# Constants and weights prepared in an earlier stage, the routed gate and up products split in fp32r, and longer runs for the combine and pair reads

### What is the reference?

```python
def _L0_ffn_ref(x, phi, scale, w1, b1, w2, b2):        # layer 0, soft mixture: 32 experts of 32 slots
    xn = _l2norm(x, axis=2)
    phin = scale * _l2norm(phi, axis=0)
    logits = jnp.einsum('bld,des->bles', xn, phin)
    d_w = jax.nn.softmax(logits, axis=-1)
    c_w = jax.nn.softmax(logits.reshape(b, l, E * S), axis=-1)
    slots = jnp.einsum('bld,bles->besd', xn, d_w)
    h = jax.nn.gelu(jnp.einsum('besd,edh->besh', slots, w1) + b1[:, None, :], approximate=False)
    eo = jnp.einsum('besh,ehd->besd', h, w2) + b2[:, None, :]
    eo = eo.reshape(b, E * S, d)
    return jnp.einsum('bkd,blk->bld', eo, c_w)
...
def _swiglu(xf, wg, wu, wd):                           # layer 1, routed mixture: 8 experts, the best 2 of a token, and a shared one
    return jax.nn.silu(xf @ wg.T) * (xf @ wu.T) @ wd.T
```

### What was edited?

Constants and weights of a stage are loaded and prepared in a stage before it. The patch stage loads the images in whole rows on two queues, quantises them by colour, and also folds the batch norm and computes the norms of the router matrix; that matrix is scaled and split during spiking attention. During combine the constants of decay attention are loaded and folded, and its value gates are computed two batch rows at a time, with only the last pair left for the next stage; the routed experts' gate and up weights are kept with 128 and 64 rows instead of twice 96. The weights of the shared expert are turned at the start of the routed mixture. The combine weights and expert outputs are read with 1024 slots laid out as 8p+g instead of 128g+p, so that a partition reads one run; for that the transposes of the combine weights read every eighth column. The two outputs of each token are read back in runs of four tokens a partition, 96 and 6 partitions apart. In the routed tiles each of the two products (gate, up), before two accumulated matmuls in fp32, is five accumulated matmuls in fp32r over high and low parts of rows and weights; the parts of the weights are made by ScalarE and VectorE while the shared expert runs, the low part of the rows by VectorE in each tile.

```diff
+            ch.link(nc.vector.tensor_tensor(thr_c[:, :], prm_c[:, 0, :], prm_c[:, 3, :], ALU.subtract))
+            ch.link(nc.vector.tensor_tensor(thr_c[:, :], thr_c[:, :], inv_c[:, :], ALU.mult))
+            ch.link(nc.vector.tensor_tensor(thr_c[:, :], thr_c[:, :], prm_c[:, 2, :], ALU.add))
+            ch.link(nc.vector.tensor_scalar(thr_c[:, :], thr_c[:, :], -1.0, 2.0, ALU.mult, ALU.add))
+            nc.vector.tensor_tensor(thr_d[:, :, :], ident[0:DC, 0:DC].unsqueeze(1).to_broadcast([DC, 6, DC]),
+                                    thr_c[:, 2:8].unsqueeze(2).to_broadcast([DC, 6, DC]), ALU.mult)
+
+            dve.wait_ge(s["bias_in"], 16)
             for q in range(4):
                 dve.wait_ge(s["product"], q + 1)
                 nc.vector.scalar_tensor_tensor(emb[:, q, :], psum[0:100, 2 + q, 0:D], yscale[0:100, :],
                                                bias[0:100, :], ALU.mult, ALU.add).then_inc(s["scaled"], 1)
+
...
             for k in range(KC):
                 act.wait_ge(s["turned"], KC + k + 1)
                 nc.scalar.copy(imgT[:, k, :, :, :].rearrange("p b y x -> p (b y) x"),
                                turn_ps[k % 2][:, 0:400].rearrange("p (x a) -> p a x", x=5)).then_inc(s["evacuated"], 1)
-
-
-def spiking_attention(nc, t, psum):
+            act.wait_ge(s["norm2"], 1)
+            nc.scalar.activation(norm[:, :], norm[:, :], ACT.Sqrt).then_inc(s["norm_root"], 1)
...
 
             factor(0)
             factor(1)
+            pool.dma_start(t["x2_dram"].rearrange("b n d -> (b n d)")[0:SLOTS].rearrange("(g p) -> p g", p=128), pre.norm[:, :],
+                           allow_slow_non_contiguous=True).then_inc(s["norm_out"], 16)
+            pool.wait_ge(s["norm_out"], 16)
+            pool.dma_start(phi_norm[:, :], row_bc(t["x2_dram"].rearrange("b n d -> (b n d)")[0:SLOTS], 128)).then_inc(s["norm_in"], 16)
+            pool.wait_ge(s["norm_in"], 16)
+            nc.gpsimd.tensor_tensor(phi[:, :, :], phi[:, :, :], phi_norm[:, :].unsqueeze(1).to_broadcast([128, 2, SLOTS]),
+                                    ALU.mult).then_inc(s["phi_scaled"], 1)
...
@@ -348,24 +444,8 @@
             ch = Chain(dve, s["chain"], s["passed"])
             nc.vector.memset(h[:, :, 2, :], 0.0).then_inc(s["cleared"], 1)
             nc.vector.memset(hr[:, :, 2, :], 0.0).then_inc(s["cleared"], 1)
-            nc.vector.memset(ones[:, :], 1.0).then_inc(s["ones_ready"], 1)
-            dve.wait_ge(s["consts_in"], 8 * 16)
-
-            nc.vector.tensor_scalar(prm_c[:, 4, :], prm_c[:, 4, :], LN_EPS, None, ALU.add).then_inc(s["var_ready"], 1)
-            dve.wait_ge(s["root"], 1)
-            ch.link(nc.vector.reciprocal(inv_c[:, :], prm_c[:, 4, :]))
-            ch.link(nc.vector.tensor_tensor(inv_c[:, :], inv_c[:, :], prm_c[:, 1, :], ALU.mult))
-            ch.link(nc.vector.tensor_tensor(thr_c[:, :], prm_c[:, 0, :], prm_c[:, 3, :], ALU.subtract))
-            ch.link(nc.vector.tensor_tensor(thr_c[:, :], thr_c[:, :], inv_c[:, :], ALU.mult))
-            ch.link(nc.vector.tensor_tensor(thr_c[:, :], thr_c[:, :], prm_c[:, 2, :], ALU.add))
-            ch.link(nc.vector.tensor_scalar(thr_c[:, :], thr_c[:, :], -1.0, 2.0, ALU.mult, ALU.add))
-            nc.vector.tensor_tensor(thr_d[:, :, :], ident[0:DC, 0:DC].unsqueeze(1).to_broadcast([DC, 6, DC]),
...
             make_xs(TURNS - 1)
+            dve.wait_ge(s["phi_hi"], 1)
+            nc.vector.tensor_tensor(phins[:, 1, :], phi[:, 0, :], phins[:, 0, :].bitcast(FP32), ALU.subtract).then_inc(s["phi_rest"], 1)
+            nc.vector.tensor_tensor(phins[64:128, 2, :], phi[64:128, 1, :], phins[64:128, 2, :].bitcast(FP32),
+                                    ALU.subtract).then_inc(s["phi_rest"], 1)
             residual(TURNS - 1, 1, TURNS // 2 - 1)
...
+            nc.scalar.copy(phins[:, 0:3:2, :], phi[:, :, :]).then_inc(s["phi_hi"], 1)
...
+def by_partition(t):
+
+    return t["cwT_dram"].rearrange("b g p n -> b (g p n)").rearrange("b (p g n) -> b p g n", p=128, g=NG)
...
-                        sp.dma_start(t["cwT_dram"][GROUP * q + r, :, :, 0:NPATCH].rearrange("g p n -> p g n"),
+                        sp.dma_start(by_partition(t)[GROUP * q + r, :, :, 0:NPATCH],
                                      cwT[:, u, :, 32 * r:32 * r + NPATCH]).then_inc(stored[u], 16)
                 else:
-                    sp.dma_start(t["cwT_dram"][b, :, :, NPATCH:N].rearrange("g p n -> p g n"), cwT[:, u, :, :]).then_inc(stored[u], 16)
+                    sp.dma_start(by_partition(t)[b, :, :, NPATCH:N], cwT[:, u, :, :]).then_inc(stored[u], 16)
...
-
-            nc.vector.tensor_scalar(nrm, psum[:, 0:2, :].rearrange("p a b -> p (a b)"), 1e-24, None, ALU.max).then_inc(s["norm2"], 1)
-            dve.wait_ge(s["root"], 1)
-            ch.link(nc.vector.reciprocal(nrm, nrm))
-            ch.link(nc.vector.tensor_scalar(nrm, nrm, scale[:, :], None, ALU.mult))
-            ch.link(nc.vector.tensor_tensor(phin[:, :, :], phin[:, :, :], nrm.unsqueeze(1).to_broadcast([128, 2, SLOTS]), ALU.mult))
-            nc.vector.tensor_copy(phins[:, 0:3:2, :], phin[:, :, :]).then_inc(s["phin_hi"], 1)
-            dve.wait_ge(s["phin_hi"], 1)
-            nc.vector.tensor_tensor(phins[:, 1, :], phin[:, 0, :], phins[:, 0, :].bitcast(FP32), ALU.subtract).then_inc(s["phin_ready"], 1)
-            nc.vector.tensor_tensor(phins[64:128, 2, :], phin[64:128, 1, :], phins[64:128, 2, :].bitcast(FP32),
...
-                                             e[:, T % 2, 128 * g:128 * g + 128], ident[:, :])
+                                             e[:, T % 2, g:SLOTS:NG], ident[:, :])
...
+def first_layer(nc, t, psum):
 
     with nc.sbuf_tensor("slotsT", [128, 2, E0, B, S0], FP32) as slotsT:
-        dispatch(nc, t, psum, slotsT)
+        with ExitStack() as ctx:
+            room = slotsT[:, :, :, :, :].rearrange("p c e b s -> p (c e b s)")
+            pre = prepared(nc, ctx, room)
+            patches(nc, t, psum, pre, room)
+            spiking_attention(nc, t, psum, pre)
+            dispatch(nc, t, psum, slotsT, pre)
...
         @block.sync
         def _(sp):
             def load(b, u):
-                sp.dma_start(cw[:, u, :, :], t["cwT_dram"][b, :, :, :].rearrange("g p n -> p g n")).then_inc(s_in[u], 16)
-                sp.dma_start(eo[:, u, :, :], t["eo_dram"][b, :, :].rearrange("(g p) d -> p g d", p=128)).then_inc(s_in[u], 16)
+                sp.dma_start(cw[:, u, :, :].rearrange("p g n -> p (g n)"), by_partition(t)[b, :, :, :].rearrange("p g n -> p (g n)")).then_inc(s_in[u], 16)
+                sp.dma_start(eo[:, u, :, :].rearrange("p g d -> p (g d)"), t["eo_dram"][b, :, :].rearrange("(p g) d -> p (g d)", g=NG)).then_inc(s_in[u], 16)
...
+                if gates:
+                    gch.base, gch.n = SETUP + (k - 1) * ALL, 0
+                    dve.wait_ge(s["th_ready"], b - 1)
+                    gate_arguments(nc, gch, tc, th, k - 1, s["arg_ready"], k)
                 dve.wait_ge(s["lth_ready"], b + 1)
...
             def copy_gu(e, n):
                 act.wait_ge(s["wt_ps"], 3 * e + n + 2)
-                nc.scalar.copy(wguT[:, bass.ds(e, 1), n, :, :].rearrange("p x c f -> p (x c) f"), psum[0:DC, 6:8, 0:F1]).then_inc(s["wt_out"], 1)
+                act.wait_ge(kept[n], 48 * e)
+                nc.scalar.copy(stage_T[:, n, 0, :], psum[:, 6, 0:F1])
+                nc.scalar.copy(stage_T[0:64, n, 1, :], psum[0:64, 7, 0:F1]).then_inc(s["wt_out"], 1)
+                act.wait_ge(s["wt_out"], 3 * e + n + 2)
+                act.dma_start(wgu[:, bass.ds(e, 1), n, 0, :].rearrange("p x f -> p (x f)").bitcast(FP32), stage_T[:, n, 0, :]).then_inc(kept[n], 16)
+                for half in range(2):
+                    act.dma_start(wgu[64 * half:64 * half + 64, bass.ds(e, 1), n, 1, :].rearrange("p x f -> p (x f)").bitcast(FP32),
+                                  stage_T[0:64, n, 1, :]).then_inc(kept[n], 16)
...
+            nc.scalar.activation(tc.ln[:, :], tc.rate[:, :], ACT.Ln).then_inc(s["ln_ready"], 1)
...
+def gate_arguments(nc, ch, tc, th, pair, arg_ready, done):
+
     PI = 3.141592653589793
-    def sb(name, shape, dt=FP32):
-        return ctx.enter_context(nc.sbuf_tensor("gat_" + name, shape, dt))
-
-    hd = sb("hd", [128, HEADS])
-    temp = sb("temp", [128, 1])
-    pos = sb("pos", [128, 2])
...
-                nc.vector.tensor_tensor(cosw[:, tile, :, :], cosw[:, tile, :, :], nw[:, :, :], ALU.mult)
-                st = nc.vector.tensor_tensor(sinw[:, tile, :, :], sinw[:, tile, :, :], nwx[:, :, :], ALU.mult)
-            st.then_inc(s["tables_ready"], 1)
-            dve.wait_ge(s["tables_ready"], 1)
+            gate_arguments(nc, gch, tc, th, B // 2 - 1, s["arg_ready"], 1)
+            dve.wait_ge(s["arg_th"], 1)
+            gate_results(nc, gch, tc, vgate, B // 2 - 1, s["gate_ready"], 1)
...
-        cmp = sb("cmp", [TM, NT, E1, E1])
-        eq = sb("eq", [TM, NT, E1, E1])
+        cmp_ = sb("cmp", [128, NT, E1, E1])
+        eq_ = sb("eq", [128, NT, E1, E1])
```

(120 more changed lines are left out.)

551 lines of the change are left out of this document (285 added, 266 removed).

### What does the profiler show before the change?

The page is one execution under the profiler, slowest core; times in us unless marked ns, Lnnn a source line. Parts: engine busy times, 40 slices in busy tenths (PEclk is TensorE's granted clock), DMA queues, the critical chain, the costliest instruction groups (busy, mean ns, idle before and its releaser), DMA issues. The chain is left out here.

```text
span 2063.8 us, 26962 instructions
## 1 busy us (share of the span) xinstructions
PE 1726.0 (84%) x8490; PEld 1310.1 (63%) x8490; DVE 867.2 (42%) x1878; ACT 623.1 (30%) x1061; POOL 355.8 (17%) x534
## 2 busy tenths in 40 slices
PE   2994599996999999996888289999999857899990
PEld 2552334335999999996787257777777754666660
DVE  3573755532323232220333566766666335222222
ACT  1010244434444444440122234443434111122220
POOL 0110111110111111111100122222112004522220
PEclk9895789987999999998998668888987858999995
DMA  4122344424343434334885600000000001111113
GB/s 107 51 76 68 35 55 66 70 48 118 118 142 111 145 110 144 116 123 120 236 264 155 166 8 20 24 23 23 19 15 26 8 6 32 50 38 42 45 35 110
DMA packets 218059, 163.50 MB, mean 79 GB/s; under 512 B 52543, under 2 KB 205259, under 8 KB 217952
## 3 DMA queue, kind: packets, MB, share of 16 engines
q1 hardware_dynamic: 195004, 131.54, 25.2%
q0 software_dynamic: 11424, 20.23, 3.0%
q10 hardware_dynamic: 11556, 10.78, 1.6%
HBM read 112.92 MB, written 50.00 MB: 79 GB/s over the span
## 5 line engine op out<-in xcount | busy, mean ns | idle before, releaser
L1088 PE MATMUL banks<-exp_w,exp_hT 128*128 128x192 f32 x1536 | 254.6, 326 | 0.0
L1088 PEld LDWEIGHTS banks<-exp_w,exp_hT 128*128 128x128 f32 x1536 | 251.1, 190 | 2.4
L1076 PE MATMUL banks<-exp_sls,exp_w1s 128*128 128x512 f32 x960 | 232.1, 400 | 14.3 <-DVE exp_sls L1039 14.3
L1076 PEld LDWEIGHTS banks<-exp_sls,exp_w1s 128*128 128x128 f32 x960 | 182.7, 191 | 51.6 <-issue 15.0
L1025 ACT ACTIVATE exp_hT<-banks,exp_b1T 128x512 f32<-128x512 f32 x192 | 132.1, 688 | 260.9 <-PE banks L1076 260.9
L1035 DVE TENSOR_TENSOR exp_w1s<-exp_w,exp_w1s 128x768 fp32r<-128x768 f32 x32 | 30.7, 958 | 290.3 <-ACT exp_w1s L1015 290.3
L1001 POOL DMA_DIRECT2D eo_dram<-exp_eo x128 | 70.7, 553 | 434.8 <-DVE exp_eo L1049 424.2
L2704 PE MATMUL banks<-ff_wguT,moe_xsT 96*128 x368 | 132.7, 504 | 14.2 <-ACT moe_xsT L2593 14.0
L1301 PE MATMUL banks<-cmb_eo,cmb_cw 128*128 128x192 f32 x512 | 98.0, 343 | 19.0 <-DMA cmb_h<-h_dram 19.0
L2704 PEld LDWEIGHTS banks<-ff_wguT,moe_xsT 96*128 96x128 f32 x368 | 67.1, 192 | 62.6 <-issue 26.8
L2193 PE MATMUL banks<-dec_xrT,dec_w 96*128 96x153 f32 x512 | 96.6, 342 | 3.8 <-DVE dec_hid L1875 3.3
(11 more groups left out here) (381 smaller groups left out, 2893.8 us busy)
## 6 DMA issues: line engine op xcount, KB each, us to landing
exp_w<-in_L_ffn_w_dram SPq DMA_DIRECT2D x32, 576.0 KB, 4.3
exp_w<-in_L_ffn_w_dram SPq DMA_DIRECT2D x32, 384.0 KB, 6.1
exp_w<-in_L_ffn_w_dram SPq DMA_DIRECT2D x64, 192.0 KB, 6.7
eo_dram<-exp_eo POOLq DMA_DIRECT2D x128, 96.0 KB
cmb_eo<-eo_dram SPq DMA_DIRECT2D x16, 768.0 KB, 6.5
cmb_cw<-cwT_dram SPq DMA_DIRECT2D x16, 612.0 KB, 5.1
cwT_dram<-dsp_cwT SPq DMA_DIRECT2D x16, 512.0 KB, 5.0
cwT_dram<-dec_blank SPq DMA_DIRECT2D x1, 4508.0 KB, 20.0
```

Source lines behind the costliest of these rows:

```text
L1076: mm = nc.tensor.matmul(psum[:, j, :], w1s[:, wp, 128 * j:128 * j + 128], sls[:, xp, c, :], start=(n == 0), stop=(n == len(parts) - 1))
L1088: mm = nc.tensor.matmul(psum[:, 6 + n, a * D:a * D + D], hT[:, u, j, at:at + 128], w2[:, u, j, :], start=(j == 0), stop=(j == HJ - 1))
```

### How fast was the old version?

| | us |
|---|---|
| three timed runs | 2065.55, 2057.69, 2066.79 (median 2065.55) |
| the profiled execution, its own time | 2065.66 |
| its span in the profile | 2063.8 |

### What happened to the run time?

New time over old: 0.9575, so faster.

| | before | after |
|---|---|---|
| median, us | 2063.86 (4 runs, 2057.69 to 2066.79) | 1975.49 (4 runs, 1969.73 to 1980.76) |
| span of the profiled execution, us | 2063.8 | 1971.2 |

The changed kernel takes 0.9575 of the time of before, with a 95% interval of 0.9538 to 0.9612. It was forecast faster, 1959 us with a range of 1925 to 1995, and the measured time lies in it, 16 us above the point.

A forecast was written before the change was run, and what follows sets the result against it. TensorE was taken to bound the turns, with gains at empty starts and routed tiles. Terms -28 - 25 - 7 + 2 - 41 + 3 - 6 - 8 + 4 = -106 took 2065.5 to 1959.5 us; predicted 1959, range 1925 to 1995.

The forecast's parts named there:

- a doubling: Dispatch, in the strongest opposite case (2075 us): stepped reads double the transposes, +24 us; chance of slower 0.02.

### Why was the prediction right in direction and range, and where it was off?

**The main cause of the gain.** Three things take 116.8 us off: the empty starts of three stages are shorter by 62.7 us (8.8 + 29.2 + 24.7), the routed tiles by 37.6 us, the end by 16.5 us. Combine gives 27.8 us of it back. The other parts of the stages (+6.4, -9.4, -1.6, -2.9, +3.7, +0.2) add up to -3.6, and so the span of the profiled execution is 92.6 us shorter (the medians of the timed runs differ by 88.4). No run undid the starts or the split products by themselves: their shares are read from the same marks in the two traces, while the cost in combine and the gain at the end are also told by what was left out or undone.

**The starts.** Forecast: 28, 25 and 7 us off dispatch, decay attention and spiking attention, because TensorE was nearly idle while each stage prepared its constants. Measured: 29.2, 24.7 and 8.8. Right. In dispatch, loads, squares, a norm product, a reciprocal over 1,024 columns (6.55 us on VectorE) and the split into parts all stood ahead of the first product; now only the rows' own load and split do.

**The routed tiles.** Forecast: ten fp32r matmuls at 0.19 to 0.20 us each, 1.95 us for 2.84, hence 0.9 x 46 = 41 us. Measured: 2.01 us, and 220.4 - 182.8 = 37.6 us for the 46 tiles. Right. The period of a tile fell by the same 0.83 us, from 4.67 to 3.84. The low part of the rows, made by VectorE in each tile, did not hold TensorE back: the fp32r products of a tile run on without a gap. The 3 us allowed for splitting the weights beside the shared expert stand against 3.7 us for the whole stage from its start to the first tile.

**The step that failed: what the moved work costs where it goes.** Forecast: about 2 us in all the stages that take work over, and combine 6 us shorter by its long runs, since TensorE and its chain bound it. The second half was right: with the layout of the slots undone combine took 208.9 us for 201.7, so the long runs save 7.2. The first was wrong: against the 173.9 us of before, the work added to combine costs 208.9 - 173.9 = 35.0 us. The preparation of decay attention, 24.7 us shorter, was in part only moved from an empty stretch to a full one. And the copies of the routed weights are not moved work at all: the split of the routed products asks for the weights in that form, so they are a price of the 37.6 us there, and the prediction put nothing down for them in combine.

How it costs that much is shown by what was left out. Without the value gates combine was 6.2 us shorter, without the DMA copies of the routed weights 8.7, without both 24.8, at 176.9 us and, in most turns, the 9.2 us of before. Gates and copies stand in the odd turns only (batch rows 1, 3 and so on). There their costs add up: such a turn took 12.1 us, 10.7 with either one of the two left out, 9.2 with both. In the timeline of one odd turn of the changed kernel (start, us, engine, operation), cmb_xr is the scaled row, cmb_lth the tanh of its latent product, cmb_lat that product when done, and cmb_h the sum of the next row:

```profile
1001.14 0.55 DVE L1341 TENSOR_SCALAR cmb_xr<-cmb_y,cmb_r 128x192 f32<-128x192 f32 x2
1001.61 0.23 DVE L1573 TENSOR_TENSOR tc_z<-l_th 128x48 f32 x1
...
1003.92 0.51 ACTq L1374 DMA_DIRECT2D ff_wgu<-l_stage_T  x1
...
1004.54 1.19 ACTq L1376 DMA_DIRECT2D ff_wgu<-l_stage_T  x2
...
1005.22 0.21 DVE L1586 TENSOR_TENSOR tc_p<-tc_p,tc_z 128x48 f32<-128x48 f32 x1
...
1005.82 0.55 ACTq L1363 DMA_DIRECT2D cmb_stage_gu<-in_L_ffn_Wg_dram  x1
...
1006.48 0.30 ACT L1417 ACTIVATE cmb_lth<-banks 128x153 f32<-128x153 f32 x1 [2.67 <-issue]
...
1007.15 0.32 DVE L1352 SCALAR_TENSOR_TENSOR cmb_lat<-cmb_lth,banks 128x153 f32<-128x153 f32 x1 [1.72 <-ACT cmb_lth L1417]
...
1007.52 0.65 PE L1468 MATMUL banks<-cmb_wreso,cmb_lat 128*128 128x48 f32 x4 [0.93 <-DVE cmb_lat L1352]
...
1009.01 0.56 DVE L1317 TENSOR_TENSOR cmb_h<-banks,cmb_h 128x384 f32<-128x384 f32 x1 [0.77 <-DVE l_vgate L1595]
```

From cmb_xr to cmb_lat pass 6.0 us; in a turn of before they were 4.0:

```profile
1032.20 0.55 DVE L1236 TENSOR_SCALAR cmb_xr<-cmb_y,cmb_r 128x192 f32<-128x192 f32 x2
...
1036.23 0.32 DVE L1242 SCALAR_TENSOR_TENSOR cmb_lat<-cmb_lth,banks 128x153 f32<-128x153 f32 x1 [3.48 <-ACT cmb_lth L1281]
```

ScalarE reaches its tanh (cmb_lth) only at 1006.48 because it issues DMAs until 1006.37; VectorE is busy with the gates until 1005.4, and four more gate operations stand behind cmb_lat, ahead of the next row's sum. Without the gates cmb_lat still came 5.8 us after cmb_xr, but the next sum 0.6 us behind cmb_lat for 1.9. Without the copies it came 4.6 us after, right behind the gates, and the next sum 1.9 us behind it.

That the two looked cheap singly is a matter of the even turns. The eight of them took 82.5 us in the changed kernel, 84.5 without the gates, 84.5 without the copies and 75.2 without both. Without the gates VectorE waited there for the store of the row before, beside transfer engines 0.90 to 0.98 busy in six of the eight (10.5 us of such waits for 3.0). Without the copies the waits were 4.8 us, and three even turns of 10.6 to 12.2 us had a granted clock of 0.72 to 0.84, which in the changed kernel, too, went with turns of 10.8 us for 9.2. How much of the 84.5 us each of these makes stays open.

Of the copies, ScalarE's issuing and the bytes can be told apart in part. With the gates left out and the copies issued by GpSimd, the 15 turns from the first row's sum to the last took 155.4 us, against 158.8 with ScalarE issuing and 142.8 without copies. The odd turns fell from 74.3 to 64.2 us, so ScalarE's issuing costs them 10.1 (the 67.6 us without any copies hold two turns at a granted clock of 0.84). The even turns rose from 84.5 to 91.2: GpSimd's own small operation now came behind its issues (26.0 us of waits in the stage for 18.0), and the store of the row before still landed late (7.9 us of waits for 0.6). The difference of 3.4 us is thus no measure of what the issuing costs. With neither gates nor copies combine is still 3.0 us longer than before, although it has the long runs; the first row's sum comes 21.9 us into the stage for 18.1, and the rest was not parted.

**The end.** Forecast: 8 us off the 26.23 us of the read at the end, from longer runs. That read now took 17.09 us, 9.1 less, so the number came nearly true, but by luck, since the reason was another: with the row order of before and each transfer split into 96 and 6 partitions, the end took 28.7 us for 29.0 with the long runs, and the read 16.55. Transfers of 102 partitions kept 0.35 of the transfer engines busy over the end, at 124 GB/s, and 0.39 while the reads ran; the split ones 0.76, at 195, and 1.01 while the reads ran. The whole end is 16.5 us shorter, 45.5 to 29.0, because the stores of the result were split in the same way, for which nothing had been put down: from the landing of the last read to the end it took 16.2 us before and 7.8 now (ahead of the read the end lost 1.0). The Trainium skill, "DMA: Bandwidth & Descriptors", section "Why a DMA increments its semaphore by 16 and not by 1", says that a transfer uses the largest number of engines up to 16 that divides the slowest dimension of both its sides; that is 6 for 102 and 16 for 96. The trace agrees: 6 of 16 is 0.375, and 0.35 to 0.39 was measured.

**Dispatch.** Forecast: 4 us lost by the stepped transposes. The whole stage took 237.8 us with the steps and 236.9 without, but the same stage code took from 233.7 to 241.3 us in one profile or another, so a loss of 4 us can be neither read nor ruled out there. The transposes alone kept TensorE busy for 23.7 us with the steps and 22.6 without: 1.1 us, and far from a doubling. Dispatch after its start was 9.4 us shorter than before; 5.9 of these are busy time of TensorE in the same 616 records, at a granted clock of 0.92 for 0.90. What made the clock and the rest of it differ was not tried.

**Spiking attention.** After its start it took 6.4 us more. No cost of the change can be read from that. The whole stage took 150.2 us in the changed kernel's profile, and with the same code 143.2, 144.2, 144.7, 145.1, 155.2, 154.6 and 156.0 us in the other profiled runs of this study, at granted clocks of 0.80 and then 0.83, 0.86, 0.86, 0.81, 0.78, 0.78 and 0.80; before it took 152.6 at 0.87.

In sum: forecast -106, measured -92.6 in the profiled executions and -88.4 by the medians. Combine, with the added work in it, is 31.8 us above its forecast of -4 (-6 and +2); spiking attention after its start 6.4 and the routed tiles 3.4. Against that, the end is 8.5 us below its forecast of -8, dispatch after its start 13.4, the starts 2.7 and the other parts 3.6.

### What carries over to other kernels?

Work moved out of an empty start is gained there almost in full, but its price must be read in the stage that takes it: not by the engines' idle share (VectorE was busy 58 of 174 us in combine) but by where in each turn's chain the new operations and DMA issues stand. Test such additions together as well as singly, and look at the turns that carry them apart from their neighbours: here each looked cheap alone (6.2 and 8.7 us, together 24.8) because the turns in between grew while only one was gone. And look at the share of the transfer engines before blaming the length of runs: transfers of 102 partitions left nearly two thirds of them idle.

### What did the runs show of the hardware?

- Transfers of 102 partitions and 1.5 KB runs moved 124 GB/s over the end of the kernel at a share of 0.35; split into 96 and 6 they moved 197 GB/s with the same runs, and 195 with runs four times as long.
- A weight load of 128 columns that lie 32 bytes apart took 195 ns, of neighbouring ones 145 ns. The Trainium skill, "SBUF — State Buffer", section "Door 1: The DMA port swizzle", says that each access that crosses into a new 16-byte line pays a penalty; the trace agrees in direction. The 160 transposes behind these loads kept TensorE busy for 23.7 us, for 22.6 with neighbouring columns.
- An fp32r matmul of 384 columns took 0.20 us in a row of ten (2.01 us), one weight load being 0.19 us: close to the load's pace.
- The same code of spiking attention took 143 to 156 us in one execution or another, with granted clocks from 0.78 to 0.86; a turn of combine took 10.8 us at a granted clock of 0.84 and 9.2 at 1.00.
